# Window attention in a fused kernel: x from a ring of buffers, v by column tiles, another order on every engine

### What is the reference?

```python
shifted = jnp.roll(x, (-SS, -SS), axis=(1, 2))
win = shifted.reshape(B, H_ // WS, WS, W_ // WS, WS, C).transpose(0, 1, 3, 2, 4, 5).reshape(-1, N, C)
qkv = (win @ qkv_w.T + qkv_bias).reshape(-1, N, 3, NH, hd).transpose(2, 0, 3, 1, 4)
q, k, v = (qkv[0], qkv[1], qkv[2])
attn = jnp.einsum('bhnd,bhmd->bhnm', _l2n(q), _l2n(k)) * scale
attn = attn + rpb[None] + ATTN_MASK
out = jnp.einsum('bhnm,bhmd->bhnd', softmax(attn), v).transpose(0, 2, 1, 3).reshape(-1, N, C)
out = out @ proj_w.T + proj_b
x = x + _ln(roll_back(out), norm1_g, norm1_b)
```

### Which lines change?

- x comes by transfers into a ring of eight buffers `x_in`; SyncE sends a tile's when the buffer is free. TensorE turns it from there; ScalarE's copy into `x_in` is gone. GpSimd adds `norm1_b` from `x_in` into `xres`.
- Tokens of a window are ordered by column halves of four, so the copy of turned x (now on VectorE) and that of turned o (ScalarE) take one or two instructions a tile, where they took two or three.
- q and k are one product of 256 columns. v is four products of 64 columns, placed for the two halves of the heads in different lanes; VectorE writes it with one multiplication by a 0/1 selector.
- v's bias goes through the projection once in the set-up, and into the projection's bias.
- The position bias is stored in DRAM by row blocks and read back with four transfers, where there were sixteen.
- Every engine's list has a new order: `pv` stands second on TensorE, `root` last on ScalarE, the copy of turned x first on VectorE, the residual ahead of the masks on GpSimd. Semaphores of the early stages are given back and cleared.

```diff
 
-    return [(r, k) for r in range(WS) for k in range(WS)]
+    return [(r, 4 * k4 + k) for k4 in range(2) for r in range(WS) for k in range(4)]
 
...
+        n = width // 4
+        yield (tokens[:, at:at + WS * width].rearrange("p (r g k) -> p g r k", r=WS, k=4),
+               windows[:, 4 * WS * g:4 * WS * (g + n)].rearrange("p (g r k) -> p g r k", g=n, k=4))
+        at, g = at + WS * width, g + n
...
+        x_loaded = [early_sem(f"a1_x_loaded{i}") for i in range(IMG_TILES)]
+        x_in = [until_a2.enter_context(nc.sbuf_tensor(f"x_in{i}", [P, P], F32)) for i in range(IMG_TILES)]
...
+                for r2 in range(4 * half, 4 * half + 4):
+                    first = (2 * WS - 1) * (WS - 1 - r2)
+                    eng.dma_start(bias_dram[:, r2, :, :].rearrange("h j u -> j h u"), tab[:, first:first + WS * (2 * WS - 1)]).then_inc(tab_stored, 16)
...
                     dve.wait_ge(scale_mm, 1)
                     nc.vector.tensor_tensor(qmask[:, :], const("kmask"),
                                             banks[5][:, 0:1].to_broadcast([P, 4]), ALU.mult)
 
+                    dve.wait_ge(v_proj, 1)
+                    nc.vector.tensor_tensor(rows["proj_b"][0][:, :], rows["proj_b"][0][:, :], banks[0][:, 0:P], ALU.add)
...
+                    nc.tensor.matmul(banks[0][:, 0:P], v_wide[:, :], projT[:, :], start=True, stop=True).then_inc(v_proj, 1)
...
-            LAG = {"xin": 0, "turn_x": 0, "xT": 0, "qkv": 0, "qk": 0, "v": 0, "square": 0, "sums": 0, "norms": 0, "qkn": 0,
-                   "turn_qk": 1, "qkT": 1, "masks": 1, "score": 2, "root": 2, "rowsum": 3, "lroot": 3, "fold": 3, "bias": 3,
-                   "exp": 4, "pv": 4, "divide": 5, "turn_o": 5, "oT": 5, "proj": 6, "moments": 6, "rstd": 7, "ohat": 7, "residual": 8}
-            DEPTH, UNROLL = 10, IMG_TILES
+            s = {n: early_sem("a1_" + n) for n in names}
+
+            LAG = {"turn_x": 0, "xT": 0, "qkv": 0, "qk": 0, "vm": 0, "v": 0, "square": 0, "sums": 0, "norms": 0, "qkn": 0,
+                   "turn_qk": 1, "qkT": 1, "xb": 0, "masks": 0, "score": 2, "root": 2, "rowsum": 3, "lroot": 3, "fold": 3, "bias": 3,
+                   "exp": 4, "pv": 5, "rden": 5, "divide": 5, "turn_o": 5, "oT": 5, "proj": 6, "op": 6, "moments": 6, "rstd": 7,
+                   "ohat": 6, "residual": 7}
+            DEPTH, UNROLL = 9, IMG_TILES
...
                 def _(sp):
-                    wait(sp, x_loaded, 16 * PIECES)
-
-                    with sp.Fori(1, IMGS) as b:
-                        for tile in range(IMG_TILES):
-                            for p0, n, width, row, col in tile_pieces(tile):
-                                sp.dma_start(xres[p0:p0 + n * width, b * IMG_TILES + tile, :],
-                                             x[b, row:row + n, col:col + width, :]).then_inc(x_loaded, 16)
-                        wait(sp, x_loaded, b * (16 * PIECES) + 16 * PIECES, alone=True)
+                    def step(at):
+                        t = at(0)
+                        if not t or isinstance(t.count(), int) and t.count() < 4:
+                            return
+                        freed(sp, s["x_turned"], t, IMG_TILES)
+                        freed(sp, s["xb_ready"], t, IMG_TILES)
+                        tile = t.slot(IMG_TILES)
+                        for p0, n, width, row, col in tile_pieces(tile):
+                            sp.dma_start(x_in[tile][p0:p0 + n * width, :],
+                                         x[t.group(IMG_TILES), row:row + n, col:col + width, :]).then_inc(x_loaded[tile], 16)
...
-                            wait(pe, s["x_in_ready"], t.count(1, 1))
+                            wait(pe, x_loaded[t.slot(IMG_TILES)], (t.group(IMG_TILES) + 1) * (16 * PIECES[t.slot(IMG_TILES)]))
...
-                            nc.tensor.transpose(b_x[:, 0:P], x_in[t.slot(2)][:, :], ident).then_inc(s["x_turned"], 1)
+                            nc.tensor.transpose(b_x[:, 0:P], x_in[t.slot(IMG_TILES)][:, :], ident).then_inc(s["x_turned"], 1)
+                        if t := at(LAG["pv"]):
+                            wait(pe, s["p_ready"], t.count(1, 1))
+                            wait(pe, s["v_ready"], t.count(1, 1))
+                            freed(pe, s["o_ready"], t, 1)
...
-                            nc.tensor.matmul(b_qkv[:, 0:3 * P], xT[t.slot(2)][:, :, :].rearrange("p w n -> p (w n)"),
-                                             wT[:, QKV_B:QKV_B + 3, :].rearrange("p b c -> p (b c)"),
+                            nc.tensor.matmul(b_qkv[:, 0:2 * P], xT[t.slot(2)][:, :, :].rearrange("p w n -> p (w n)"),
+                                             wT[:, QKV_B:QKV_B + 2, :].rearrange("p b c -> p (b c)"),
                                              start=True, stop=True).then_inc(s["qkv_done"], 1)
+                        if t := at(LAG["fold"]):
+                            wait(pe, s["lroot_ready"], t.count(1, 1))
...
+                            mm.then_inc(s["fold_done"], 1)
...
+                        if t := at(LAG["vm"]):
+                            wait(pe, s["qk_ready"], t.count(1, 1))
+                            for w in range(2):
+                                for h in range(2):
+                                    mm = nc.tensor.matmul(b_qkv[NWIN * h:NWIN * h + NWIN, 2 * P + 64 * w:2 * P + 64 * w + 64], xT[t.slot(2)][:, w, :],
+                                                          wT[:, QKV_B + 2, :].rearrange("p (j h d) -> p h j d", h=2, d=HDIM)[:, h, :, :],
+                                                          start=True, stop=True)
+                            mm.then_inc(s["v_done"], 1)
...
-                        if t := at(LAG["fold"]):
...
-                        if t := at(LAG["pv"]):
...
-                        if t := at(LAG["xin"]):
-                            wait(act, x_loaded, 16 * PIECES + t.group(IMG_TILES) * (16 * PIECES))
-                            freed(act, s["x_turned"], t, 2)
-                            nc.scalar.activation(x_in[t.slot(2)][:, :], xres[:, t.count(), :], ACT.Copy).then_inc(s["x_in_ready"], 1)
+                        if t := at(LAG["exp"]):
+                            wait(act, s["sb_ready"], t.count(1, 1))
+                            nc.scalar.activation(prob[t.slot(4)][:, :], prob[t.slot(4)][:, :], ACT.Exp).then_inc(s["p_ready"], 1)
...
-                        if t := at(LAG["xT"]):
-                            wait(act, s["x_turned"], t.count(1, 1))
-                            freed(act, s["qkv_done"], t, 2)
-
-                            for w, k, part in window_parts(b_x[:, 0:P].rearrange("p (o n) -> p o n", o=1), t.slot(IMG_TILES) % 2):
-                                window = xT[t.slot(2)][:, w, :].rearrange("p (r c) -> p r c", c=WS)
-                                last = nc.scalar.activation(window[:, :, k:k + part.shape[-1]], part[:, 0, :, :], ACT.Copy)
-                            last.then_inc(s["xT_ready"], 1)
...
+                            wait(act, s["o_turned"], t.count(1, 1))
+                            freed(act, s["proj_done"], t, 2)
+                            for part, window in window_parts(oT[t.slot(2)], b_o[:, 0:P], t.slot(IMG_TILES) % 2):
+                                last = nc.scalar.activation(part, window, ACT.Copy)
+                            last.then_inc(s["oT_ready"], 1)
+                        if t := at(LAG["root"]):
...
+                        if t := at(LAG["xT"]):
+                            wait(dve, s["x_turned"], t.count(1, 1))
+                            freed(dve, s["v_done"], t, 2)
+                            for part, window in window_parts(b_x[:, 0:P], xT[t.slot(2)][:, :, :].rearrange("p w n -> p (w n)"), t.slot(IMG_TILES) % 2):
+                                last = nc.vector.tensor_copy(window, part)
+                            last.then_inc(s["xT_ready"], 1)
+                        if t := at(LAG["rden"]):
+                            wait(dve, s["pv_done"], t.count(1, 1))
+                            nc.vector.reciprocal(rden[t.slot(2)][:, :].rearrange("p (g o) -> p g o", o=1),
+                                                 heads_of[:, :, HDIM:HDIM + 1]).then_inc(s["rden_ready"], 1)
+                        if t := at(LAG["op"]):
...
+                            freed(dve, s["pv_done"], t, 8)
+                            nc.vector.tensor_tensor(vx[t.slot(8)][:, :, :, :].rearrange("p w j (h e) -> p (w j) h e", h=2)[:, :, :, 0:HDIM],
+                                                    b_qkv[:, 2 * P:3 * P].rearrange("p (g o d) -> p g o d", o=1, d=HDIM).to_broadcast([P, HEADS, 2, HDIM]),
+                                                    const("hsel").rearrange("p (a h b) -> p a h b", a=1, b=1).to_broadcast([P, HEADS, 2, HDIM]),
+                                                    ALU.mult).then_inc(s["v_ready"], 1)
                         if t := at(LAG["bias"]):
...
-                            freed(dve, s["pv_done"], t, 8)
```

(123 more changed lines are left out.)

116 lines of the change are left out of this document (36 added, 80 removed).

### Where does the old version spend its time?

One profiled execution on the slowest core, in us unless ns is written; L12 is line 12 of the kernel. 1 busy time (PEld: TensorE's weight loads), 2 busy tenths in 40 slices (PEclk: granted clock), 3 DMA queues, 4 the chain that ended last, 5 costly groups with the idle time before them and its releaser, 6 DMA issues. The chain is left out here.

```text
span 2139.8 us, 54071 instructions
## 1 busy us (share of the span) xinstructions
PE 1755.9 (82%) x15565; PEld 1395.3 (65%) x15565; DVE 1469.1 (69%) x5115; ACT 1297.2 (61%) x3308; POOL 1468.8 (69%) x1756
## 2 busy tenths in 40 slices
PE   1788888888888879999599888986399998989850
PEld 0566666666666659998366666664299998878740
DVE  3577777777777748998589888886366665555520
ACT  1688888888888855554488777774244444434410
POOL 2377777777777756777247666567378777878786
PEclk7799999999999989999699999998699999999975
DMA  3111100000000000000012111112578787777743
GB/s 78 36 35 32 34 12 0 0 0 0 0 0 0 1 1 1 0 0 0 5 41 68 58 55 60 55 51 70 146 154 161 161 160 145 136 139 141 133 51 29
DMA packets 171244, 120.47 MB, mean 56 GB/s; under 512 B 30346, under 2 KB 148322, under 8 KB 170978
## 3 DMA queue, kind: packets, MB, share of 16 engines
q1 hardware_dynamic: 118956, 81.87, 14.0%
q0 software_dynamic: 49088, 35.69, 11.9%
q10 hardware_dynamic: 3078, 1.57, 0.3%
HBM read 74.85 MB, written 46.71 MB: 57 GB/s over the span
## 5 line engine op out<-in xcount | busy, mean ns | idle before, releaser
L1544 POOL DMA_INDIRECT out_dram<-c_yw,c_ids x284 | 462.5, 1628 | 154.1 <-DMA out_dram<-c_yw,c_ids 60.1
L1378 POOL DMA_INDIRECT lists<-b_listed,b_slots x256 | 250.0, 976 | 140.4 <-issue 69.0
L756 POOL TENSOR_TENSOR qm<-qkT,qmask 128x256 f32<-128x256 f32 x256 | 156.9, 613 | 176.6 <-ACT qkT L667 152.3
L724 DVE TENSOR_TENSOR prob<-s_bank,bias_tab 128x1024 f32<-128x1024 f32 x128 | 156.8, 1225 | 52.8 <-PE s_bank L603 52.8
L614 PE MATMUL bank<-vx,prob 128*64 128x144 f32 (+7 forms) x4096 | 186.9, 244 | 0.0
L1476 ACT ACTIVATE c_xT<-s_bank 128x512 f32<-128x512 f32 x71 | 42.5, 598 | 234.4 <-PE s_bank L1443 231.0
L614 PEld LDWEIGHTS bank<-vx,prob 128*64 128x64 f32 x4096 | 174.1, 137 | 13.5 <-issue 0.2
L1011 PE MATMUL s_bank<-b_xT,wT 128*128 128x512 f32 x256 | 139.8, 655 | 26.3 <-ACT b_xT L1110 20.8
L671 ACT ACTIVATE root<-s_bank 128x1024 bf16<-128x1024 f32 x128 | 131.0, 1024 | 46.4 <-PE s_bank L593 46.4
L593 PE MATMUL s_bank<-qm,km 64*128 64x256 f32 x1024 | 147.9, 408 | 0.0
L1521 DVE TENSOR_TENSOR c_yw<-c_ys,c_weight 128x512 f32<-128x512 f32 x71 | 49.5, 697 | 129.2 <-DMA out_dram<-c_yw,c_ids 126.8
(11 more groups left out here) (249 smaller groups left out, 4864.9 us busy)
## 6 DMA issues: line engine op xcount, KB each, us to landing
c_rowsin<-lists SPq DMA_DIRECT2D x71, 260.0 KB
c_w1e<-in_L_ffn_W_dram SPq DMA_DIRECT2D x71, 256.0 KB
c_w2e<-in_L_ffn_W_dram SPq DMA_DIRECT2D x71, 256.0 KB
c_b2e<-in_L_ffn_b_dram SPq DMA_DIRECT2D x71, 64.0 KB
out_dram<-c_yw,c_ids POOLq DMA_INDIRECT x284
lists<-b_listed,b_slots POOLq DMA_INDIRECT x256, 2.3
xres<-in_x_dram SPq DMA_DIRECT2D x48, 64.0 KB
out_dram<-xres SPq DMA_DIRECT2D x48, 64.0 KB
```

What stands on the lines that cost most here:

```text
L724: nc.vector.tensor_tensor(prob[t.slot(4)][:, :], scores[t.slot(2)][:, :], bias_tab[:, kind, :], ALU.add).then_inc(s["sb_ready"], 1)
L756: nc.gpsimd.tensor_tensor(qm[a][:, w, :, :], qkT[a][:, NWIN * w:NWIN * w + NWIN].rearrange("p (o n) -> p o n", o=1).to_broadcast([P, 4, NW ...
L1378: pool.indirect_dma_start(lists, bass.IndirectOffsetOnAxis(ap=slots[t.slot(4)][:, 2 * j + k:2 * j + k + 1], axis=0), listed[t.slot(4)][:, ...
L1544: pool.indirect_dma_start(out, bass.IndirectOffsetOnAxis(ap=ids[t.slot(2 * YW)][:, j:j + 1], axis=0), yw[t.slot(YW)][:, j, :], None, compu ...
```

### What were the times without the change?

| what | value |
| --- | --- |
| time, median of 3 runs (lowest, highest) | 2144.85 us (2140.72, 2145.24) |
| the profiled execution: its time, its span | 2141.62 us, 2139.8 us |
| granted TensorE clock, mean of the span | 0.934 |
| PE busy in the span | 1755.9 us (82%) |
| DVE, ACT, POOL busy in the span | 1469.1, 1297.2, 1468.8 us (69%, 61%, 69%) |
| PE busy in 200 to 400 us (attention) | 176.34 of 200 us |
| PE busy in 800 to 900 us (the stage after) | 99.52 of 100 us |

### What was predicted before the run?

TensorE (PE) was to become the bound at 4.85 us plus leftover waits, taken as 4.97 a tile: 0.53 us less on 128 tiles, 67 us, and perhaps 2 us in the set-up, giving 2076 us (2050 to 2110).

### What happened to the run time?

New time over old: 0.9757, so faster.

| what | before | after |
| --- | --- | --- |
| median of 4 runs (lowest to highest) | 2144.31 us (2140.72 to 2145.24) | 2091.96 us (2089.38 to 2093.09) |
| ratio, 95% interval | 1 | 0.9757 (0.9744 to 0.977) |
| profiled execution, its span | 2141.62, 2139.8 us | 2090.87, 2089.1 us |
| first and last turn of x on TensorE, of 128 | 50.76, 753.91 us | 48.52, 702.49 us |
| from the last turn of x to the end | 1385.9 us | 1386.6 us |

The kernel is 52.4 us faster, all of it in or ahead of the attention stage. The first and the last turn of x are 127 steps apart: 703.2 us before, 654.0 us after, 5.54 and 5.15 us a step (the stage's uneven first steps included). That is 49.2 us; 2.2 us come from a first turn that is earlier; the stages behind kept their length.

The account below looks back on a forecast made before the run.

Parts of the forecast that it names:

- Direction and range: Whole kernel: 2076 us, range 2050 to 2110; chance 0.94 of faster by over 0.2%, 0.04 of slower.
- Both waits of PE go, and PE becomes the bound: Attention stage: TensorE's idle 0.66 us a tile, before turning x and before the row sums, goes; TensorE then sets the period.
- PE's own work stays, at 4.85 us a tile; the v products give back what q and k save: Attention stage, TensorE: q and k at 256 columns save about 0.3 of 0.89 us; four v products give that back.
- The loop runs over ScalarE's copy of x: Attention stage before: loop of about 5.5 us: TensorE scores, ScalarE root, norms, x copy, TensorE turn, ScalarE xT, TensorE products.
- VectorE gains 0.3 us and loses 0.42: Attention stage: VectorE takes on xT, about 0.3 us, and writes v in about 0.45 instead of 0.87, staying near 4.1.
- The pv product covers the copy of turned x: Attention stage: turned x gets the whole of the pv product to be copied in; the 17.4 us wait in 300 goes.
- ScalarE falls from 4.5 to 3.8 us a tile: Attention stage: ScalarE loses the x copy (0.31 us) and xT (0.37 us), falling from 4.5 to about 3.8 a tile.
- The wait for the band shrinks: Set-up: VectorE's 8.23 us of waiting for the band shrinks by perhaps 2 us net of an extra copy.

### Why was the prediction right, and where it was wrong?

The main cause of the outcome: before, TensorE was held by two loops, chains of work over several engines that return to their start one step later, and the change opened both. The longer one went over VectorE, which wrote v for 0.92 us late in its step and had no wait from the bias addition to the normalised o, for which TensorE's turn of o, the scores and the next bias addition waited in turn. It set seven steps of eight, 5.45 us on average. The other went over ScalarE's copy of x; it set the eighth step, 6.07 us, and stood right behind in the others, for with v written earlier they still took 5.28. In the kernel before, with x by the ring alone, 7.4 us went, by the eighth step, while the other seven kept their length (5.45 and 5.46 us); with the write of v ahead of the bias addition alone, 21.0 us; with both, 51.6 us (2091.25 us, ratio 0.9762, 0.9746 to 0.9778), as much as the whole change (2091.96 us, ratio 0.9757, 0.9744 to 0.977).

- *Direction and range: right.* 2076 us (2050 to 2110) was forecast, 2091.96 us measured, a gain of 52.4 us where 69 were expected.
- *"Both waits of PE go, and PE becomes the bound": right.* TensorE was busy 200.00 of 200 us in the steady stretch, and the waits of 16.9 and 17.4 us in 300 us are 0.0. One row of weight loads in after shows idle time (the fold's, 19.3 us in 300, put down to ScalarE); in the step from 402.63 us ScalarE's write had ended 0.22 us before that load, so it was not what held it.
- *"PE's own work stays, at 4.85 us a tile; the v products give back what q and k save": wrong, and the miss in the sum.* The step is 5.17 us with no wait in TensorE's matmul rows, where 4.97 was forecast, 4.85 of work and 0.12 of waits. Start to start, the four v products take 0.39 us, and the q and k product fell only from 0.85 to 0.63, where 0.3 was to be saved: a net 0.17 us. The turn of x grew by 0.10 and the scores by 0.09. (Of the 0.85 before, 0.10 was a wait for the normalised o that no matmul row shows: with v moved it was 0.75.) The saving is 0.35 us a steady step where 0.53 was forecast, 23 us less in 128 tiles. The stage's first steps gave some 5 us more than that (49.2 us over 127 steps, where 127 x 0.35 is 44.5), which nothing in the prediction had foreseen.
- *Why the turn of x and the scores take longer.* That no wait lies behind it is read from the starts; it was not tested by a run of its own. They do where the next product has another tile shape: the turn of x to a product of the same 128x128 takes 0.16 us (before, and with the product with v put last), to one of 128x64 it takes 0.26 us; the scores (64x128) take 0.97 us ahead of the 64x128 fold, 1.06 ahead of the 128x128 turn of x, and 1.07 ahead of the 128x64 product with v; the product of 384 columns takes 0.75 ahead of the 128x128 turn of o and 0.85 ahead of the 64x128 fold. A step of after has nine such changes of shape, one of before five. The Trainium skill, TensorEngine Tiling (Array Packing), Key Properties, says that changing the tiling mode drains TensorE. These starts agree with it, at about 0.1 us a change.
- *"The loop runs over ScalarE's copy of x": wrong for seven steps of eight.* The rows of waits named only ScalarE, so the longer loop, over VectorE, was missed. By the argument of the prediction the removal of the x copy should have brought its 0.30 us a tile; alone it brought 7.4 us in all, since 0.33 us a tile of waiting for the write of v took its place. The forecast's gain came only because the change also writes v early, ahead of the bias addition, a move that the prediction had given no price. That part of the hit was luck.
- *"VectorE gains 0.3 us and loses 0.42": right in size.* The copy of turned x is 18.5 us for 58 tiles, 0.32 each, and v is 0.415 us where it was 0.88. It matters: with v by four pieces again in the kernel after, the time was 2104.69 us, 12.7 us more, though TensorE had less to do.
- *"The pv product covers the copy of turned x": right.* With the product with v (pv) last in TensorE's step again the time was 2102.29 us, and a wait of 0.22 us before the row sums was back.
- *"ScalarE falls from 4.5 to 3.8 us a tile": wrong in size, and without effect on the time.* It was busy for 161.45 of 200 us, 4.17 us a step. The forecast took off the whole rows of the two copies, but rows of ScalarE overlap (before, the x copy stands from 401.00 to 401.31 us and the next instruction starts at 401.21). A copy of the same size put back on ScalarE in the kernel after, read by nobody, left 2091.82 us.
- *"The wait for the band shrinks", VectorE's wait for the bias table from DRAM: wrong.* It grew from 8.23 to 9.52 us. The stage still starts 2.2 us earlier, as the table's values were ready 3.9 us earlier; why was not isolated.

So the change did two kinds of things. The ring and the early write of v opened both loops. The rest (turned x on VectorE, `pv` second, v by column tiles) removed the waiting that these two leave on TensorE (0.30 us before the row sums, and some 0.25 before the turn of o, which comes 1.00 us after the q, k, v product where 0.75 is seen without the wait), and made TensorE's own step about as much longer: a steady step is 5.17 us and the 127 steps are 654.0 us either way (49.74 to 703.74 us with the two parts alone). That the rest as a whole nets to zero follows from the two equal times; which of its parts could be left out of the full kernel was tried for v by column tiles (12.7 us slower without it) and for the place of `pv` (10.3 us) only. The new token order, the new set-up and the new order on the other engines have no run of their own.

### What carries over to other kernels?

When several engines run in order and in lockstep, the largest waits can name one loop among several, and not the longest: follow each engine's list for a stretch with no idle time that closes on itself, and look for a piece nobody needs soon (here the write of v) that stands ahead of one that all wait for. Opened alone, the two loops here showed 7.4 and 21.0 of the 51.6 us that they gave together, so a small gain from one is no proof that it is not needed. Look at the lengths of single steps too: here the ring's 7.4 us lay in one step of eight. When work is split into smaller tile shapes to relieve another engine, add up its starts on TensorE, with the changes of shape, before calling it free.

### What was unexpected of the hardware and its records?

A matmul row can show 0.0 us of idle while its weight load waited: the turn of o had no idle time in its matmul row before, and 27.8 us (0.51 us a tile) in its load's row. Only about 0.10 us of it a tile held TensorE up: from the q, k, v product to the turn of o it took 0.85 us, and with v written early 0.75. On VectorE the instruction count told more than the elements: four writes of v of 64 lanes and 64 elements took 0.22 us each, 0.88 a tile, and the one that replaced them, 128 lanes of 256 elements, half of them zeros, 0.415 us.
